# A drain behind each scatter DMA that GpSimd issues, in a fused FFN, attention and FFN kernel

**Profile.** How to read it: one execution, slowest core, us unless ns; L and a number is a source line. 1 busy time by engine, 2 the same in 40 slices (tenths; PEclk the granted TensorE clock), 3 DMA queues, 4 the chain that set the end, 5 groups by cost and what they waited for, 6 DMA issues and landing times.

```text
span 1264.6 us, 22123 instructions
## 1 busy us (share of the span) xinstructions
PE 998.3 (79%) x6993; PEld 601.2 (48%) x6993; DVE 775.0 (61%) x1851; ACT 500.8 (40%) x825; POOL 367.1 (29%) x423
## 2 busy tenths in 40 slices
PE   3635398778889999989998999998997645598674
PEld 3513298665333444434443444443435424598552
DVE  6526166645777778777786768876825343367433
ACT  1101055433024555545654555554572111355230
POOL 5662702523340220002100040102013726305444
PEclk9777589989667999989999999997998667699797
DMA  9310144513511041301213013110000101245412
GB/s 326 105 56 27 52 117 123 138 53 96 119 33 43 1 107 40 78 3 44 68 38 77 3 54 93 44 37 1 3 3 1 46 29 55 87 125 145 119 44 69
DMA packets 84263, 85.39 MB, mean 68 GB/s; under 512 B 11732, under 2 KB 73444, under 8 KB 81700
## 3 DMA queue, kind: packets, MB, share of 16 engines
q1 hardware_dynamic: 50950, 55.28, 16.7%
q0 software_dynamic: 8192, 16.79, 4.6%
q10 hardware_dynamic: 25024, 12.06, 3.2%
HBM read 52.48 MB, written 37.45 MB: 71 GB/s over the span
## 4 chain that ended last, share of the span: by engine, by line
PE 46%; DMA 15%; issue 14%; DVE 11%; another core or an unknown queue 6%; ACT 2%; DVEq 2%; POOL 2%; POOLq 1%; ACTq 0%
PE banks L1578 9%; PE banks L1548 9%; DMA region_a<-sorted_y,pos 7%; DMA region_c<-sorted_y,pos 7%; PE banks L1561 7%; PE banks L1487 4%; PE banks L1474 4%; DVE nmax L1191 3%; PE banks L1551 2%; PE banks L1376 2%; PE banks L1564 2%; PE banks L1397 2%; DVE work L1078 1%; ACT work L877 1%
## 5 line engine op out<-in xcount | busy, mean ns | idle before, releaser
L877 ACT ACTIVATE work<-banks 128x1024 f32<-128x1024 f32 (+3 forms) x384 | 297.9, 812 | 279.6 <-PE banks L1564 162.8
L1191 DVE TENSOR_REDUCE nmax<-banks 128x1 f32<-128x512 f32 (+3 forms) x432 | 275.6, 667 | 65.6 <-PE banks L1548 35.2
L1548 PE MATMUL banks<-ks,qs 75*128 75x512 bf16 (+3 forms) x576 | 192.8, 363 | 30.3 <-DVE nmax L1191 17.1
L1078 DVE SCALAR_TENSOR_TENSOR work<-work,banks 128x512 f32<-128x512 f32 x156 | 106.8, 685 | 156.4 <-ACT work L758 60.5
L1578 PE MATMUL banks<-work,vaug 128*9 128x512 f32 (+3 forms) x1536 | 169.1, 514 | 0.0
L1561 PE MATMUL banks<-qs,ks 78*128 78x512 bf16 (+3 forms) x576 | 161.9, 344 | 2.9 <-ACT work L877 2.9
L1487 PE MATMUL banks<-region_c,work 128*128 128x128 f32 x736 | 109.7, 297 | 61.9 <-DVE work L1078 51.1
L653 POOL DMA_INDIRECT sorted_x<-region_b,pos x128 | 123.6, 966 | 104.6 <-DVEq L1058 59.7
L1191 DVE TENSOR_REDUCE nmax_late_keys<-banks 128x1 f32<-128x384 f32 (+3 forms) x176 | 111.7, 642 | 64.7 <-PE banks L1551 58.6
L1548 PEld LDWEIGHTS banks<-ks,qs 75*128 75x128 bf16 x576 | 57.0, 101 | 189.3 <-DVE nmax L1191 92.1
L1413 PE MATMUL banks<-w,work 128*128 128x128 f32 x512 | 76.3, 301 | 74.0 <-DVE xs L1086 40.5
(11 more groups left out here) (160 smaller groups left out, 1179.1 us busy)
## 6 DMA issues: line engine op xcount, KB each, us to landing
xld<-sorted_x SPq DMA_DIRECT2D x92, 128.0 KB
sorted_y<-ysb ACTq DMA_DIRECT2D x92, 128.0 KB
qs<-q_scr SPq DMA_DIRECT2D x36, 192.0 KB
ks<-k_scr SPq DMA_DIRECT2D x36, 192.0 KB
q_scr<-qp SPq DMA_DIRECT2D x20, 256.0 KB
k_scr<-kp SPq DMA_DIRECT2D x12, 256.0 KB
region_c<-q_scr SPq DMA_DIRECT2D x12, 192.0 KB
region_c<-k_scr SPq DMA_DIRECT2D x12, 192.0 KB
```

Of the source, the lines that this page charges most:

```text
L877: nc.scalar.activation(pT[s % 2][pair][:, :, 0:w], ps_s[pair][:, :, 0:w], ACT.Exp).then_inc(s_e, 1)
L1191: nc.vector.tensor_reduce(dst, ps_1[n % 2][:, 0:len(pieces) * w].rearrange("p (h j) -> p h j", j=w), axis=AXX, op=ALU.max, negate=True).th ...
L1548: last = mm(dst, qs[g][0:PASS1_ROWS, h, it * P:(it + 1) * P], ks[g][0:PASS1_ROWS, h, j0:j0 + w], start=True, stop=not diagonal)
```

**Starting point.**

| | before |
|---|---|
| median of 3 runs | 1268.37 us |
| the profiled execution | 1266.45 us |
| its span | 1264.6 us |
| TensorE busy | 998.3 us (79%) |
| VectorE busy | 775.0 us (61%) |
| ScalarE busy | 500.8 us (40%) |
| GpSimd busy | 367.1 us (29%) |
| scatter DMAs issued by GpSimd | 128, busy 123.6 us, mean 966 ns |
| mean granted TensorE clock | 0.869 of full speed |

**Task.**

```python
x = x + 0.5 * ffn(layernorm(x), router_w, rms_w, w1, w2, rms_w_s, w1_s, w2_s)
x = x + attn(layernorm(x), w_qkv, w_proj)      # 16 heads of 8, causal, ALiBi
x = x + 0.5 * ffn(layernorm(x), router_w, rms_w, w1, w2, rms_w_s, w1_s, w2_s)

def ffn(x):                                    # x: [B*T, 128]
    gates = softmax(x @ router_w)              # 14 experts
    top_v, top_i = top_k(gates, 2)
    masked = scatter(top_v at top_i) / (sum + EPS)
    one = lambda rw, W1, W2: silu(x * rsqrt(mean(x * x) + RMS_EPS) * rw @ W1) @ W2
    return sum_e masked[:, e] * one(expert e) + sum_s one(shared s)
```

**Change tried.** GpSimd executes a drain after each of the 128 scatter DMAs. A drain holds back the next instruction of the engine until the ones ahead of it have finished. Nothing else is changed; the gathers get none.

```diff
                         nc.gpsimd.indirect_dma_start(
                             out=sorted_x[r], out_offset=bass.IndirectOffsetOnAxis(ap=pos[r][:, k, t:t + 1], axis=0),
                             in_=xh_tile(r * GT + t), in_offset=None).then_inc(s_moved[n % MOVE_SEMS], 16)
+                        pool.drain()
```

**Outcome.** Run time went up by 7.4%.

The kernel with the drains takes 1356.26 us (median of 10 runs, 1350.42 to 1361.54), the kernel before 1263.42 us over its 10 runs: 1.0738 times as long, 95% interval 1.0703 to 1.0773, or 93 us more. The profiled execution took 1348.23 us, with a span of 1346.4 us.

What follows compares the result with a forecast made beforehand. The prediction took the stretch after each FFN's second scatter group to follow the scatters' end. Of up to 4.5 us per group, 3 us in all reach the end: 1268.4 + 3 = about 1271 us, range 1245 to 1290 us.

Steps and rivals of the forecast that it cites:

- The price of a drain: Behind each scatter on GpSimd: a drain adds at most 0.14 us, so a scatter takes 1.26 to 1.40 us.
- The slack of the first group: After each FFN's first 32 scatters: up to 4.5 us of delay is free, as GpSimd then idles 23.85 us.
- That the other engines get to work when the scatters end: Second group of each FFN: pair work follows the scatters' end, so 1 to 4 us each reach the end.
- The relief that the prediction named as an argument against a slower kernel: Gaps behind scatters return some of 26 us of stalls per FFN, time near 1240 us; faster by over 1%: 0.2.
- The strongest way to a slower kernel: Drain waits for descriptors, about 0.4 us a scatter, in both second groups: 26 us more, 1294 us; slower by over 1%: 0.24.

**Why the prediction was wrong.**

**The main cause.** The kernel takes 1356.26 us instead of 1263.42 us, and the prediction was 1271 us. With a drain behind it, a scatter costs GpSimd 3.03 us instead of 1.26 us, because the drain holds the next one back for 2.06 us where there had been 0.30 us. The 64 scatters of an FFN then run in one row, in the first FFN to 248 us where they had ended at 155.84 us. The pairs of group 0 have been done since 198 us by then, and TensorE waits 53.6 us for the second group's loads. The first gather, in which GpSimd fetches the results of group 0, starts 2.7 us after the last scatter, at 251.07 us instead of 207.97 us, and in the second FFN at 1222.87 us instead of 1137.39 us. From there on the kernels take nearly the same time (123.5 and 127.2 us), so 85.5 us at that point become the 82 us between the spans of the two profiled executions; the medians lie 93 us apart. When a wait for each scatter's own landing took the drain's place (2.50 us a scatter), the gather began at 224.41 us and the kernel took 1298.34 us. With the gap changed and nothing else of the work, the time moved.

**The price of a drain: the term that failed.** The prediction added at most 0.14 us a scatter, taken from two small arithmetic operations with a drain between them. It measured 2.06 - 0.30 = 1.76 us more a scatter, over ten times as much. A drain must be priced behind the kind of instruction that it follows. Behind an indirect DMA it lasts beyond the descriptor work: in windows of the kernel after, for the scatter that started at 110.36 us, the data move here, and the next one starts 1.3 us later, at 113.38 us.

```profile
111.61:111.86 0.25, 0.00 (x0) 0.00 (x0) 0.00 (x0) 0.00 (x0) 0.00 (x0) 0.50 0.00 0
111.86:112.11 0.25, 0.00 (x0) 0.00 (x0) 0.00 (x0) 0.00 (x0) 0.00 (x0) 0.50 0.78 262
112.11:112.36 0.25, 0.00 (x0) 0.00 (x0) 0.00 (x0) 0.00 (x0) 0.00 (x0) 0.50 0.02 0
```

The scatter's record had ended at 111.32 us. The Trainium skill, Perfetto Trace Analysis, section DMA Instruction — SWDGE (GPSIMD), says that the profiler ends such a record when the last descriptor is generated, not when the data have moved; the 0.5 us between 111.32 us and the transfer agree. A busy time of 0.96 us was no bound on how long something that waits for the scatter can take.

The Trainium skill, DMA: Bandwidth & Descriptors, section Anatomy of one DMA — SWDGE (gpsimd) path, puts about 2.0 us of fixed time on one such DMA, most of it until the write is confirmed. The trace agrees in size: with a wait for the landing a scatter landed 2.2 us after its start, and the next one began 2.50 us after it.

The prediction also held that the 0.14 us was the only price of a drain in the trace of the kernel before. That trace has another, behind the gathers, which have no drains of their own (here the last gather of a group of 32 and the next two small operations):

```profile
367.40 0.94 POOL L667 DMA_INDIRECT region_c<-sorted_y,pos  x1 [0.31 <-issue]
410.30 0.20 POOL L605 TENSOR_TENSOR var_eps<-mv,ln_eps 128x8 f32<-128x8 f32 x1 [41.95 <-DVEq L1275]
413.26 1.68 POOL L607 TENSOR_TENSOR rstd<-var_eps,minus_half 128x8 f32<-128x8 f32 x1 [2.77 <-issue]
```

The drain between the last two takes 2.77 us, 42 us after the last gather was issued, and the same 2.77 us behind the other group of 32. With a drain behind every gather it is 0.15 us there. With waits for the landing in place of drains, the first drain behind 64 scatters, all landed, held GpSimd back for 6.20 us instead of 0.94 us. Both differences come to 0.082 us for each DMA without a drain of its own, (2.77 - 0.15) / 32 and (6.20 - 0.94) / 64. So a drain waits not only for DMAs in flight. The two differences fit a drain that also makes up for something that each DMA since the last drain has left behind; what that would be stays open.

**The slack of the first group.** The prediction let the first group's delay disappear in the 23.85 us in which GpSimd waits behind it. That holds for 4.5 us of delay; for 32 x 1.76 = 56 us it does not, and the second group began 32 us late as well. With drains in the second group alone, where the first kept its slack, the kernel took 1292.09 us and not 1356.

**That the other engines get to work when the scatters end.** The prediction let the pair work follow the end of the second group's scatters. This was half right. The other engines did stand still because the scatters were dense: with a gap behind every scatter ScalarE's waits for nothing that the profile can name fell from 95.3 to 1.4 us. Two readings under this step were wrong. Steady pair work began 4 us after the last scatter, not 8 us, as that scatter ended at 155.84 us. And the line of SyncE's queue in which a load seems to last 27.10 us shows no load that landed late. It puts two issues of 0.37 us together:

```profile
133.34 0.37 SPq L520 DMA_DIRECT2D xld<-sorted_x  x1
160.06 0.37 SPq L520 DMA_DIRECT2D xld<-sorted_x  x1
```

The relief that the prediction named as an argument against a slower kernel is real, but in the kernel with a drain behind all it was swallowed, since TensorE then waited for rows. It can be had alone. With a drain behind every second scatter the kernel took 1236.26 us, and behind every fourth 1201.17 us, 5.3% less than before. The 26 us of stalls in each FFN that the prediction counted were even too few: in the last of these kernels the first gather came 35 us earlier in the first FFN, and the time fell by 70 us where the prediction's relief ended near 1240 us.

**The strongest way to a slower kernel.** It was that the drain waits until the descriptors are written out. The direction was right, as a drain does wait for more of the DMA than the gap of 0.30 us shows, but the price was 0.4 us a scatter, for which no row stood, instead of 1.76 us, and it was charged to the second groups alone. Even so it came to 1294 us, outside the prediction's own range of 1245 to 1290 us, and 1356 us lay far beyond both. The same sum with 1.76 us, 64 x 1.76 = 113 us, would have been too much, since it leaves the relief out.

**The place of a drain.** The later theory, that drains in the first group alone are free since TensorE does not yet need the second group, failed too: that kernel took 1312.22 us. Group 0's rows came at 149 us, and group 1's dense scatters then ran beside group 0's pairs and held them up until 198 us. The gather began 28.3 us late although the scatters were done at 190 us.

**What to carry to other kernels.**

Price a drain or a wait by the instruction that it stands behind, and for a DMA by its landing, not by the busy time of its record; and look for every drain in the trace, the ones far behind a row of DMAs too. Where the other engines show waits on nothing of their own while one engine issues DMAs without a gap, try one gap in four: here that took 5.3% off, while a gap behind each cost 7.4%. Look for the one event that both the delay and the relief must pass (here the first gather), since its time in the trace orders all variants.

**What the runs showed of the hardware.**

- A drain behind an indirect DMA that writes 128 rows of 512 bytes to HBM kept GpSimd's next DMA back for 2.06 us after the record's end, and 0.53 us longer than a wait on the DMA's own semaphore. Behind a gather the distance from start to start was mostly 3.3 to 3.4 us, with single ones up to 9.9 us.
- The first drain behind indirect DMAs without drains took about 0.08 us for each of them, though they had all landed: 2.77 us behind 32 gathers (0.15 us where each gather had a drain) and 6.20 us behind 64 scatters (0.94 us where each scatter had one). The 2.77 us stood 42 us after the last gather.
- Indirect DMAs issued every 1.26 us without a gap hold up the other engines, though the DMA engines are only 12 to 16% busy (windows of the kernel before). The instructions of VectorE's short searches, a load and a search in turn, went out mostly 0.7 or 1.4 us apart instead of 0.15 us for both. A gap of some 2 us after at most four scatters removes most of it (ScalarE's waits fall from 95.3 to 9.9 us). Which resource is held was not tested. The program has no semaphore wait between those searches, so late semaphore updates can't be all of it; late instructions would look like this, and it stays open.
